# Thought stage: 32-column groups for the wide products, fused norm affine, gate products between the steps

### Which function is being tuned?

```python
def _L1_ffn_ref(x, in_gamma, in_beta, agg_w, agg_b, pn_gamma, pn_beta, d1_w, d1_b, d2_w, d2_b, bc_w, bc_b, gate_w, gate_b, out_gamma, out_beta):
    ...
    x_norm = layer_norm(x, in_gamma, in_beta)
    thought = x_norm[:, -1, :] @ agg_w + agg_b              # 8 x 256
    for _ in range(K_STEPS):                                # 4 steps, each needs the one before
        t = layer_norm(thought, pn_gamma, pn_beta)
        t = jax.nn.gelu(t @ d1_w + d1_b, approximate=False) # 8 x 1024
        thought = thought + (t @ d2_w + d2_b)
    broadcast = (thought @ bc_w + bc_b)[:, None, :]
    gate = jax.nn.sigmoid(x @ gate_w + gate_b)              # 2048 x 256
    out = x + gate * broadcast
    return layer_norm(out, out_gamma, out_beta)
...
x = x + _L1_ffn_ref(_layernorm(x, axis=-1), ...)
```

### Which lines change?

The product up is made with the 8 rows (padded with zeros to 32 columns) stationary and the weights moving, in four groups of 32 output partitions, each for 256 of the 1024 columns. Gelu and the bias then work on 128x256. The result is transposed in two 128x128 pieces, and the product down goes in four groups as well, each summing its own quarter of the contraction; a product with a 0/1 matrix (select) adds the four partial sums. The norm's five operations on VectorE become four, of which one stands before the wait for GpSimd. The gate products of sequences 0 and 1 stay ahead of the chain; the others are placed inside steps 0 to 2, and ScalarE's sigmoids and z writes are placed between the Gelus. Two more small tables are loaded.

```diff
-    HB = hidden // P
+    HB, GROUP = hidden // P, 32
+    GROUPS = P // GROUP
+    PER = hidden // GROUPS
...
-        columns = st.sb("columns", [P, HB + 2 * KT])
+        columns = st.sb("columns", [P, 2 * KT])
+        hidden_bias, select = st.sb("hidden_bias", [P, PER]), st.sb("select", [P, B])
...
-        current_t, act_in, acted = st.sb("current_t", [P, KT, B]), st.sb("act_in", [P, HB, B]), st.sb("acted", [P, HB, B])
+        current_t, act_in, acted = st.sb("current_t", [P, KT, GROUP]), st.sb("act_in", [P, PER]), st.sb("acted", [P, PER])
+        acted_t, parts = st.sb("acted_t", [P, PER]), st.sb("parts", [P, C])
...
-        ROUNDS = 3 + steps
-        t_bank, wide_bank, row_bank = bank[4], bank[5], bank[6]
+        LOADS = 16 * 6
+        t_bank, wide_bank, row_bank, turned_bank, sum_bank = bank[4], bank[5], bank[6], bank[7], bank[3]
...
-                def gates(i):
-                    for par in range(2):
-                        b = 2 * i + par
-                        need(pe, gate_ready, b - 1)
-                        for c in range(KT):
-                            n = 0
-                            for kt in range(KT):
-                                for a, m in ((0, 0), (0, 1), (1, 0)):
-                                    z = (core.norm_t_high, core.norm_t_low)[m]
-                                    ins = nc.tensor.matmul(bank[par][:, c * S:(c + 1) * S], gate_w[a][:, kt, c * P:(c + 1) * P],
-                                                           z[:, kt, bass.ds(b * S, S)], start=(n == 0), stop=(n == 5))
-                                    n += 1
-                        ins.then_inc(gate_done, 1)
+                def gates(b):
+                    need(pe, gate_ready, b - 1)
+                    for c in range(KT):
+                        n = 0
+                        for kt in range(KT):
+                            for a, m in ((0, 0), (0, 1), (1, 0)):
+                                z = (core.norm_t_high, core.norm_t_low)[m]
+                                ins = nc.tensor.matmul(bank[b % 2][:, c * S:(c + 1) * S], gate_w[a][:, kt, c * P:(c + 1) * P],
+                                                       z[:, kt, b * S:(b + 1) * S], start=(n == 0), stop=(n == 5))
+                                n += 1
+                    ins.then_inc(gate_done, 1)
 
                 gates(0)
-                with pe.Fori(1, PAIRS) as i:
-                    gates(i)
-
-                pe.wait_ge(loaded, 64)
+                gates(1)
+                pe.wait_ge(loaded, LOADS)
+                pe.wait_ge(blank_ready, 1)
 
                 def transpose_current(n):
                     pe.wait_ge(current_ready, n + 1)
...
                     ins.then_inc(current_t_done, 1)
                     pe.wait_ge(current_t_ready, n + 1)
 
-                def by_rows(at, operands, count):
-
-                    for kt in range(count):
-                        ins = nc.tensor.matmul(row_bank[0:B, 0:C], operands[:, kt, :], w[:, at + kt * C:at + (kt + 1) * C],
-                                               start=(kt == 0), stop=(kt == count - 1))
-                    ins.then_inc(product_done, 1)
-
-                def by_columns(at, width):
-
-                    for c in range(width // P):
-                        for kt in range(KT):
-                            ins = nc.tensor.matmul(wide_bank[:, c * B:(c + 1) * B],
-                                                   w[:, at + kt * width + c * P:at + kt * width + (c + 1) * P],
-                                                   current_t[:, kt, :], start=(kt == 0), stop=(kt == KT - 1))
-                    ins.then_inc(product_done, 1)
+                def up():
+
+                    for kt in range(KT):
+                        for g in range(GROUPS):
+                            at = D1 + kt * hidden + g * PER
+                            ins = nc.tensor.matmul(wide_bank[g * GROUP:(g + 1) * GROUP, 0:PER], current_t[:, kt, :], w[:, at:at + PER],
+                                                   start=(kt == 0), stop=(kt == KT - 1))
+                    ins.then_inc(up_done, 1)
+
+                def down(n):
+
+                    pe.wait_ge(acted_ready, n + 1)
+                    for j in range(PER // P):
+                        ins = nc.tensor.transpose(turned_bank[:, j * P:(j + 1) * P], acted[:, j * P:(j + 1) * P], core.ident[:])
+                    ins.then_inc(turned, 1)
+                    pe.wait_ge(turned_ready, n + 1)
+                    for j in range(PER // P):
+                        for g in range(GROUPS):
+                            at = D2 + (g * (PER // P) + j) * C
+                            ins = nc.tensor.matmul(row_bank[g * GROUP:(g + 1) * GROUP, 0:C], acted_t[:, j * P + g * GROUP:j * P + (g + 1) * GROUP],
+                                                   w[:, at:at + C], start=(j == 0), stop=(j == PER // P - 1))
+                    ins.then_inc(parts_done, 1)
+                    pe.wait_ge(parts_ready, n + 1)
+                    nc.tensor.matmul(sum_bank[0:B, 0:C], select[:], parts[:], start=True, stop=True).then_inc(product_done, 1)
 
                 transpose_current(0)
-                by_rows(AGG, current_t, KT)
+                for kt in range(KT):
+                    ins = nc.tensor.matmul(sum_bank[0:B, 0:C], current_t[:, kt, 0:B], w[:, AGG + kt * C:AGG + (kt + 1) * C],
+                                           start=(kt == 0), stop=(kt == KT - 1))
+                ins.then_inc(product_done, 1)
                 for n in range(steps):
+                    if 2 * n + 2 < B:
+                        gates(2 * n + 2)
                     transpose_current(1 + n)
-                    by_columns(D1, hidden)
-                    pe.wait_ge(acted_ready, n + 1)
-                    by_rows(D2, acted, HB)
+                    up()
+                    if 2 * n + 3 < B:
+                        gates(2 * n + 3)
+                    down(n)
                 transpose_current(1 + steps)
-                by_columns(BC, C)
+                for c in range(KT):
+                    for kt in range(KT):
+                        at = BC + kt * C + c * P
+                        ins = nc.tensor.matmul(wide_bank[:, c * B:(c + 1) * B], w[:, at:at + P], current_t[:, kt, 0:B],
+                                               start=(kt == 0), stop=(kt == KT - 1))
+                ins.then_inc(product_done, 1)
...
-                with act.Fori(0, PAIRS) as i:
-                    for par in range(2):
-                        b = 2 * i + par
-                        act.wait_ge(gate_done, b + 1)
-                        for c in range(KT):
-                            ins = nc.scalar.activation(gate[:, c, bass.ds(b * S, S)], bank[par][:, c * S:(c + 1) * S],
-                                                       ACT.Sigmoid, bias=columns[:, HB + c:HB + c + 1])
-                        ins.then_inc(gate_ready, 1)
-                for b in range(B):
+                act.wait_ge(loaded, LOADS)
+                def gates(b):
+                    act.wait_ge(gate_done, b + 1)
+                    for c in range(KT):
+                        ins = nc.scalar.activation(gate[:, c, b * S:(b + 1) * S], bank[b % 2][:, c * S:(c + 1) * S],
+                                                   ACT.Sigmoid, bias=columns[:, c:c + 1])
+                    ins.then_inc(gate_ready, 1)
+
+                def normed(b):
                     for t in (b * QT, b * QT + 1):
                         ins = nc.scalar.activation(z[:, t, :], x[:, t, :], ACT.Identity, bias=core.shift[:, t:t + 1],
                                                    scale=core.rstd[:, t:t + 1])
                     ins.then_inc(z_ready, 1)
+
+                gates(0)
+                gates(1)
                 for n in range(steps):
+                    if 2 * n + 2 < B:
+                        gates(2 * n + 2)
                     act.wait_ge(act_in_ready, n + 1)
                     nc.scalar.activation(acted[:], act_in[:], ACT.Gelu).then_inc(acted_ready, 1)
+                    if 2 * n + 3 < B:
+                        gates(2 * n + 3)
+                    for b in range(n * B // steps, (n + 1) * B // steps):
+                        normed(b)
...
+                nc.vector.memset(current_t[:], 0.0).then_inc(blank_ready, 1)
+                dve.wait_ge(blank_ready, 1)
 
                 def norm8(source, target, n, gamma=None, beta=None):
                     after(nc.vector.bn_stats(stats8[:], source[:]))
                     nc.vector.bn_aggr(meanvar8[:], stats8[:]).then_inc(var8_ready, 1)
                     dve.wait_ge(var8_ready, n + 1)
+                    if gamma is None:
+                        dve.wait_ge(rstd8_ready, n + 1)
+                        after(nc.vector.tensor_scalar(target[:], source[:], meanvar8[:, 0:1], rstd8[:, 0:1], ALU.subtract, ALU.mult))
+                        return
```

(72 more changed lines are left out.)

### What did one profiled run look like?

How to read it: one execution, slowest core, us unless ns; L and a number is a source line. 1 busy time by engine, 2 the same in 40 slices (tenths; PEclk the granted TensorE clock), 3 DMA queues, 4 the chain that set the end, 5 groups by cost and what they waited for, 6 DMA issues and landing times. The chain is left out here.

```text
span 3172.3 us, 64476 instructions
## 1 busy us (share of the span) xinstructions
PE 2638.1 (83%) x19745; PEld 2208.9 (70%) x19747; DVE 1942.3 (61%) x5977; ACT 1542.5 (49%) x4638; POOL 911.7 (29%) x804
## 2 busy tenths in 40 slices
PE   6985984899976599999948499999999995179996
PEld 5653553666654499999926399999999982147775
DVE  5666324788762788788833467777777774025554
ACT  5874222899971555555543344444444543013332
POOL 2111784111101322222244400010101104716664
PEclk8985755999986699999979799999999997589998
DMA  6002555800010101010024333333333226437776
GB/s 185 2 28 112 90 93 158 300 2 2 2 42 1 66 34 51 29 57 35 21 115 132 129 99 104 101 93 89 103 101 104 81 73 267 153 107 122 121 126 152
DMA packets 191475, 291.76 MB, mean 92 GB/s; under 512 B 30304, under 2 KB 158488, under 8 KB 188416
## 3 DMA queue, kind: packets, MB, share of 16 engines
q1 hardware_dynamic: 152256, 226.07, 22.3%
q0 software_dynamic: 38976, 62.68, 10.3%
HBM read 110.55 MB, written 94.22 MB: 65 GB/s over the span
## 5 line engine op out<-in xcount | busy, mean ns | idle before, releaser
L609 PE MATMUL bank<-norm_t_high,w 128*128 128x256 f32 (+1 forms) x2176 | 446.6, 287 | 8.3 <-DVE w L791 8.3
L757 ACT ACTIVATE probs<-bank,neg_max 128x256 f32<-128x256 f32 (+1 forms) x512 | 224.4, 443 | 396.9 <-DVE inv L866 389.0
L609 PEld LDWEIGHTS bank<-norm_t_high,w 128*128 128x128 f32 x2176 | 363.2, 194 | 8.9 <-issue 8.9
L1175 ACT ACTIVATE probs<-neg_scores,bound 128x256 f32<-128x256 f32 (+1 forms) x768 | 366.9, 486 | 3.5 <-DVE bound L1246 3.1
L609 PE MATMUL bank<-norm_t_low,w 128*128 128x256 f32 (+1 forms) x1088 | 309.9, 285 | 0.0
L1246 DVE CUSTOM_DVE_ANT_0 neg_scores<-bank,table 128x256 f32<-128x256 f32 (+1 forms) x768 | 261.7, 397 | 63.3 <-PE bank L1087 63.3
L895 POOL TENSOR_TENSOR summed<-turned 128x512 f32<-128x512 f32 x64 | 82.5, 1289 | 713.3 <-DVE turned L817 713.3
L2248 POOL DMA_INDIRECT sums<-shared,norm_t x127 | 198.0, 1559 | 175.9 <-ACT shared L2059 75.7
L667 PE MATMUL bank<-k,q 128*128 128x256 f32 (+1 forms) x1536 | 244.6, 295 | 0.0
L872 DVE SCALAR_TENSOR_TENSOR x_sb<-bank,inv,x_sb 128x256 f32 (+1 forms) x512 | 224.3, 480 | 24.3 <-DVE inv L866 13.6
L609 PE MATMUL bank<-w,out_t 128*128 128x256 f32 x1536 | 227.4, 284 | 11.1 <-DVE out_t L858 11.0
(11 more groups left out here) (395 smaller groups left out, 6014.5 us busy)
## 6 DMA issues: line engine op xcount, KB each, us to landing
z<-norm_t_high SPq DMA_DIRECT2D x96, 256.0 KB, 2.5
z<-norm_t_low SPq DMA_DIRECT2D x96, 256.0 KB, 2.5
rows<-blank SPq DMA_DIRECT2D x1, 21336.0 KB, 65.0
norm_t<-rows SPq DMA_DIRECT2D x127, 168.0 KB
q_turned<-halves SPq DMA_DIRECT2D x256, 64.0 KB
k_turned<-halves SPq DMA_DIRECT2D x256, 64.0 KB
staged<-in_attention SPq DMA_DIRECT2D x12, 1280.0 KB, 6.5
weights<-in_experts SPq DMA_DIRECT2D x1, 13376.0 KB
```

Of the source, the lines that this page charges most:

```text
L609: ins = nc.tensor.matmul(out, stationary(a), moving(c), start=(kt == 0 and m == 0), stop=(kt == n - 1 and m == 2))
L757: ins = nc.scalar.activation(probs[j % 2][:, t, 0:width], s_bank[j % 2][:, score_columns(causal, t)], ACT.Exp, bias=neg_max[j % 2][:, t:t ...
L1175: ins = nc.scalar.activation(probs[q % 2][g][:, t, 0:width], neg_scores[g][:, t, 0:width], ACT.Exp, bias=bound[q % 2][:, g, t:t + 1], scal ...
```

### How long did it take before?

| | |
|---|---|
| time, median of 3 runs | 3171.74 us (3166.86 to 3179.17) |
| profiled execution, its own time | 3174.08 us |
| its span | 3172.3 us |
| PE busy | 2638.1 us (83%) |
| DVE busy | 1942.3 us (61%) |
| ACT busy | 1542.5 us (49%) |
| POOL busy | 911.7 us (29%) |
| granted TensorE clock, 931 to 960 us | 0.85 |
| granted TensorE clock, 960 to 976 and 976 to 997 us | 0.64 |
| thought stage, its first load issued | 920.97 us |
| message written (the chain's end) | 1036.90 us, 0.17 us long |

### Did it help?

The kernel now needs 1.7% less time.

The changed kernel took 3119.48 us (median of 8 runs, 3116.52 to 3123.03) against 3173.62 us of the kernel before (median of 8 runs). The ratio is 0.983, with a 95% interval of 0.9818 to 0.9842: 54 us less, of a program of four layers in which the change touches one stage.

A forecast was written before the change was run, and what follows sets the result against it. The thought stage was taken as bounded by a serial chain whose start TensorE's order sets. Start 12, steps 29 (33.6 - 4.5) and hold 1 sum to 42 us less: 3130 us, range 3118 to 3145.

The forecast's parts named there:

- The earlier start: Start of the chain: with six of eight gate products moved behind it, the first transposition comes 12 us sooner.
- The products: Products up and down in each step: overlapping groups of 32 columns bring 12.5 us to about 2.5.
- The gates between the steps: Between products up and down in steps 0 to 2: too little room, so each step gives back 1.5 us.
- The hold in the fourth step: Chain's end: copy of thought into current stalls on GpSimd's additions about 8 us, against 9.4 before, leaving about 1 us.
- The fused norm: VectorE's norm in each step of the chain: the fused form saves 0.8 us a step.
- The tail: Rest of the stage behind the fourth step: it keeps its length.
- The other side: In the steps: groups don't overlap, 16 products take 7 us, Gelus late, clock lower; 3160 us, within 0.5%, chance 0.05.

### Why was the prediction right, and where it was not?

The prediction was 3130 us, within 3118 to 3145, faster by over 0.5% with 0.94. Measured were 3119.48 us, 1.5 us above the lower end. The stage gained 52.2 us where 42 were forecast, so the middle of the forecast was 10 us off and the width of the range carried it: the steps gained 3.2 us more than forecast and the fourth step's hold 8 us more, and the tail lost 1.2.

**The main cause of the outcome.** A serial chain of four steps on 8 rows bounded the stage, and three things shortened it. It starts 11.9 us sooner, mostly because the gate products of six of the eight sequences no longer stand ahead of it in TensorE's order; its four steps, the hold of the fourth left aside, shrank from 68.9 to 36.7 us, because the two wide products fell from about 12.5 us a step to 2.1; and a hold of 9.4 us in the fourth step, where an operation of VectorE's norm lasted as long as GpSimd's eight additions of beta, is gone. Behind the fourth step 1.2 us are given back. Taken apart by runs: with the grouped products alone on the kernel before, the stage shrank by 18.2 us (kernel 3151.46 us); with everything except the grouped products, by 25.8 us (3144.98 us); together by 52.2 us. The 8.2 us over the sum come only when both are there.

**The earlier start (forecast 12 us): right.** The thought ahead of the first step came 35.05 us behind the stage's first load before and 23.18 after, 11.87 us sooner. With all gates put back first the start moved by 9.56 us; the other 2.3 us come with the gates written out instead of in a loop, where TensorE waited 0.87 to 0.95 us three times for ScalarE. With the gates in the loop and the grouped products, the thought came at 35.21 us, as before.

**The products (forecast 12.5 us down to about 2.5 a step): right in the overlap, lucky in the number.** The prediction took from another stage of the same kernel that products with 32 stationary columns overlap, at 0.07 us a pass. Up and down took 1.07 us each at full clock, 0.067 us a pass. But the forecast counted 8 passes a product, 0.6 us, and doubled them for a half clock. The profile records 16 passes for the 8 products (each fp32 product stands there twice), so 1.07 us is the time at full clock; at half clock it is 1.94, as the run with all gates first shows. The count was half of what it should be and the clock twice what was assumed, and the two errors cancel. With the same passes 128 columns wide, so that none could overlap, they took 3.72 us each at the same clock and the stage 21.9 us more (that kernel writes all quarters to one place, so it serves for the time alone). Narrowness alone does not give it either: the product ahead of the chain, 8 stationary columns wide and not in groups, takes 1.03 us for only 4 passes. On the overlap the Trainium skill says the same ("TensorE: Matmul & The Clock Gate", Part 3, Measured speedup vs the span model): matmuls in different column tiles run side by side and a pack lasts about as long as one of them. The traces agree, with a factor of 3.5 for four groups.

**The gates between the steps (forecast to give back 1.5 us in each of three steps): mis-sized, and the sign of the whole effect was wrong.** They cost 0.4 us in each of the three steps: the turning of the Gelu's result starts 0.87 us behind Gelu's start, against 0.47 without gates. And they pay. With all gates first, the granted clock was 0.68 in the first step and 0.50 behind it instead of 1.00, the products took 1.94 instead of 1.07 us from the second step on, and the steps 10.4 to 11.0 us instead of 8.9. So the gates in the gaps gained 6.75 us over four steps net of their cost; the forecast charged 4.5 us for them. The fourth step, which has no gates, shows it inside one kernel: its product up still takes 1.07 us at a clock of 1.00, its product down 1.94 at 0.50, and the step 10.08. The steps without the hold gained 32.2 us where 29 were forecast.

**The gates do not do this alone.** I then held that gate products keep the clock up whatever stands beside them. That theory fell: with the old products and the gates between the steps, the clock was 0.67 to 0.78 over the steps, the first two took 16.8 us, and the stage 118.5. The clock falls from 1.00 to 0.50 during the old product up itself, while TensorE is recorded busy for 5.99 of 6.00 us. What sets the old product apart, its many weight loads, its 8 moving columns or its length, no run separates, so why the clock falls there stays open. The clock, 6.75 us by the run with the gates first, and Gelu's wait for the z writes, 2.5 us in step 1 of the grouped products alone, add up to 9.3 us, about the 8.2 that the two halves gain only together; this is argued from those runs and has no run of its own.

**The hold in the fourth step (forecast: it moves to the copy of the thought that ends the chain, about 8 us, net gain 1 us): this is the step that failed.** The prediction put it that the copy would "stall on them instead". The additions came where the prediction had them, behind the z writes that follow the last Gelu, and ran beside the copy, 9.88 us of them, but the copy took 0.71 us instead of 0.28. The gain was 9.4 us less 0.4, which is 9 instead of 1, and these 8 us are most of the 10 us by which the sum was short. The runs tell place from form: the fused operation alone, at the old place right behind the start of the additions, was held for 9.93 us; with the z writes alone moved, so that the additions start behind the last Gelu, the fourth step fell from 27.05 to 17.38 us and the copy waited 0.74 us. So it was moving ScalarE's writes that removed the hold.

The traces show what the copy waits for. In all five kernels in which it meets the additions (waits of 0.21 to 0.74 us) it ends 0.13 to 0.15 us behind the end of the addition then running, if the eight are taken as equally long (1.23 us each, an estimate from 9.87 or 9.88 us for eight). So it gets in between two additions, where the norm's operation ended only behind the last of the eight. VectorE's operations that take an input from TensorE's result banks were not lengthened beside the same additions (partial sums 0.42 us, thought 0.41). Why a tensor_scalar and a scalar_tensor_tensor did not get in between as the copy did stays open: they differ in the operation and also in having come just as the first addition began. The Trainium skill ("SBUF — State Buffer", SBUF: two separate sides) has VectorE and GpSimd share a pair of ports that one of them holds for a whole instruction. The copy's waits of less than one addition agree with that; the 9.8 us, which last through eight instructions, do not follow from it.

**The fused norm (forecast 0.8 us a step): right in the chain, smaller by itself.** In the changed kernel the way from the thought to the transposition is 2.63 us in place of 3.40. Alone on the kernel before, the fused norm moved the time by a ratio of 0.9997 (0.9985 to 1.0009), which is no change clear of the noise, and the stage by 1.4 us instead of 3.2, since the wide products took 1.7 us more in that profiled run, more of them at the lower clock. Whether the shorter norm caused that is not shown.

**The tail (forecast: same length): 1.2 us longer up to the message.** The last product ran at a clock of 0.50, 1.88 us against 1.19, and the copy waited 0.4. From the message to the next stage both kernels take 28.4 us.

**The other side (forecast: no overlap of the groups, late Gelus and a lower clock would end at 3160 us).** With no overlap the kernel took 3137.5 us, 1% less than before. Its stage of 113.9 us is 4.6 us shorter than that with the old products in their place (118.5), so even then the time would have been inside the range, because the start, the hold and the clock still paid.

### What carries over to other kernels?

In a serial chain of small products, ask first what stands ahead of it in each engine's order, then make the few rows stationary and pack products of 32 columns side by side: 16 passes took 1.07 us instead of 3.72 here. Independent TensorE work placed in the chain's gaps can pay twice, as it fills idle time and can keep up the clock that the chain's own products run at: a step took 8.88 us with it and 11.02 without. It did not do so beside the old products, so check the granted clock by step and within each product. When you take a cost per pass from another stage, count the passes as the profile does, and note the clock. When an operation of VectorE lasts over 20 times its usual length (9.80 us for 0.40), look at GpSimd's timeline beside it, and move what releases GpSimd's work rather than the operation that is held.

### What did the hardware show that I had not expected?

- TensorE recorded as busy is not the same as TensorE that keeps its clock: 3.00 us busy of 3.00, with weights of 128x128 and 8 moving columns each, at a granted clock of 0.50 (1.2 of 2.4 GHz), fallen from 1.00.
- TensorE busy for 6.62 of 9.00 us, in short stretches of grouped products and gates, held a clock of 1.00 for three steps; 5.9 of 11.0 us without the gates ran at 0.50.
- VectorE's operation on 8x256 lasted 9.80 and 9.93 us, through eight additions of GpSimd in a row when it came 0.1 us behind the first; copies of the same size in the midst of such a row waited 0.21 to 0.74 us, each until about the end of the addition then running.
